# Packing the retention state of two images in 64 columns, and applying the convolution's masks in ScalarE's activations

### What is the reference?

```python
y = relu(batchnorm(einsum('oc,bchw->bohw', conv1_w, x) + conv1_b))     # x: 8 x 64 x 64 x 64
wdyn = einsum('ok,bkhw->bohw', conv2_w, y) + conv2_b                   # 9 taps for each pixel
h = einsum('bckhw,bkhw->bchw', unfold3x3(x), wdyn).reshape(8, 4096, 64)
h = concatenate([cls_tok, h], axis=1)
n = layernorm(h)
Q, K, V = xpos(n @ W_Q), xpos(n @ W_K, downscale=True), n @ W_V
h = h + einsum('bnm,bmv->bnv', einsum('bnd,bmd->bnm', Q, K) * D, V)    # D[n, m] = gamma**(n-m), n >= m
n = layernorm(h)
w = n @ wr + br                                                        # router
sel = top_k(w)                                                         # 2047 of 4097 tokens
out = h + n + zeros.at[sel].set(w[sel] * (gelu(n[sel] @ w1 + b1) @ w2 + b2))
```

### Which lines change?

The state of both images is kept in 64 columns, one image on partitions 0 to 63 and one on 64 to 127, so that VectorE carries it on with one instruction on 128 partitions for each chunk in place of two on 64. Its product with the queries becomes, for each slot, eight matmuls of 64 rows by 64 columns (`from_state`), issued ahead of the transposes and into two PSUM banks, which the output then accumulates on. The masks of the convolution go into ScalarE's scale and bias: three activations for each block, one for each class of columns, write `y3` directly, and VectorE's mask is gone. The last three convolution blocks of a looped pair move into the first three strips of the involution. The first half of the image after next is loaded during the feed-forward layer, and the last piece of a pair's result follows the next pair's first rotation as before, now written at the start of the retention.

```diff
-        P = sb("P", [128, PRING, 2, D])
+        P = sb("P", [128, PRING, D])
...
-        pv = ctx.enter_context(nc.psum_tensor("pv", [128, 512], fp32))
         pt = ctx.enter_context(nc.psum_tensor("pt", [128, 512], fp32))
-        ps = ctx.enter_context(nc.psum_tensor("ps", [128, 4, 512], fp32))
+        ps = ctx.enter_context(nc.psum_tensor("ps", [128, 5, 512], fp32))
+        pv = ps[:, 4, :]
+        retained = ps[:, 2:5:2, 0:128].rearrange("p u (c d) -> p u c d", c=2)
...
-            def load_image(j, buffers=(sq, sq)):
+            def load_image(j, halves=(0, 1)):
                 sp.wait_ge(s_ss, at((j[0], j[1] - 1), NORMS, LQ))
-                for n, dst in enumerate(buffers):
+                for n in halves:
+                    dst = yraw[:, 0, :, :] if n == 1 and pair(j) == 0 else sq
...
+                    if not is_last((j[0], j[1] + 1)):
+                        load_image((j[0], j[1] + 2), halves=(0,))
...
-                    load_image((j[0], j[1] + 1))
+                    load_image((j[0], j[1] + 1), halves=(1,) if pair(j) else (0, 1))
...
             def relus(j, ns=range(NCONV)):
                 for n in ns:
                     act.wait_ge(s_conv, at(j, NCONV, n + 1))
-                    act.wait_ge(s_y3, at(j, NCONV, n - 1))
-                    if n == 0:
-                        act.wait_ge(s_app, at(j, NG, 0))
-                    nc.scalar.activation(y_raw[:, n % 2, :], pa[:, n % 2, :], ACT.Relu,
-                                         bias=bns[:, 3:4], scale=bns[:, 2:3]).then_inc(s_yraw, 1)
+                    r0 = n * ROWS_PER_CONV
+                    src = pa[:, n % 2, :].rearrange("p (g w) -> p g w", w=WS)
+                    dst = y3[:, r0:r0 + ROWS_PER_CONV, :].rearrange("p h (b w) -> p (h b) w", w=WS)
+                    for rw in range(3):
+                        last = nc.scalar.activation(dst[:, :, rw:WS:3], src[:, :, rw:WS:3], ACT.Relu,
+                                                    bias=bn3[:, 1, rw:rw + 1], scale=bn3[:, 0, rw:rw + 1])
+                    last.then_inc(s_y3, 1)
...
-                    relus(j)
+                    relus(j, range(CONV_AHEAD))
...
+                        if norm2 and CONV_AHEAD + g < NCONV:
+                            relus(j, (CONV_AHEAD + g,))
...
-            def y3_mask(j, n):
-                dve.wait_ge(s_yraw, at(j, NCONV, n + 1))
-                r0 = n * ROWS_PER_CONV
-                nc.vector.tensor_tensor(
-                    y3[:, r0:r0 + ROWS_PER_CONV, :],
-                    y_raw[:, n % 2, :].rearrange("p (h w) -> p h w", w=W),
-                    const("ymask").unsqueeze(1).broadcast_to([128, ROWS_PER_CONV, W]),
-                    ALU.mult).then_inc(s_y3, 1)
...
-                if g == 0:
-                    dve.wait_ge(s_y3, at(j, NCONV, NCONV))
...
+            after(11)
+            nc.vector.tensor_tensor(bn3[:, :, :], const("ymask")[:, 0:3].unsqueeze(1).broadcast_to([128, 2, 3]),
+                                    bns[:, 2:4].unsqueeze(2).broadcast_to([128, 2, 3]),
+                                    ALU.mult).then_inc(s_bn3, 1)
...
-                for u in range(2):
-                    r = slice(64 * u, 64 * u + 64)
-                    last = nc.vector.tensor_copy(P[r, PRING - 1, u, :], P0[r, :])
-                last.then_inc(s_state, 1)
+                nc.vector.tensor_copy(P[:, PRING - 1, :], P0[:, :]).then_inc(s_state, 1)
...
                     ch = 2 * t + c
                     dve.wait_ge(s_state, at(j, CH + 1, ch + 1))
-                    for u in range(2):
-                        r = slice(64 * u, 64 * u + 64)
-                        last = nc.vector.scalar_tensor_tensor(P[r, ch % PRING, u, :], P[r, (ch - 1) % PRING, u, :],
-                                                              GAMMA ** 128.0, ps[r, 3, 64 * c:64 * c + 64],
-                                                              ALU.mult, ALU.add)
-                    last.then_inc(s_state, 1)
+                    nc.vector.scalar_tensor_tensor(P[:, ch % PRING, :], P[:, (ch - 1) % PRING, :], GAMMA ** 128.0,
+                                                   ps[:, 3, 64 * c:64 * c + 64], ALU.mult, ALU.add).then_inc(s_state, 1)
...
                 xs = X[:, :, 2 * t:2 * t + 2, :]
-                nc.vector.tensor_tensor(xs, ps[:, 2, 0:256].rearrange("p (c u d) -> p u c d", u=2, c=2), xs,
+                nc.vector.tensor_tensor(xs, retained, xs,
                                         ALU.add).then_inc(s_h2, 1)
...
-                    if not is_last(j) and k == NSLOT + 1:
-                        y3_mask((j[0], j[1] + 1), 0)
                     if 0 <= k - 3 < NSLOT:
                         add_residual(j, k - 3)
-                    if not is_last(j) and k > NSLOT:
-                        for n in ((1,), (2, 3))[k - NSLOT - 1]:
-                            y3_mask((j[0], j[1] + 1), n)
...
+                    if pair(j) > 0 and AHEAD + k < LR:
+                        result((j[0], j[1] - 1), AHEAD + k)
...
+            def result(j, r):
+                dve.wait_ge(s_yev, at(j, NQ, NQ // LR * (r + 1)))
+                nc.vector.tensor_tensor(piece(yraw, r), piece(yraw, r),
+                                        wsel[:, :, 1 + CP * r:1 + CP * r + CP].unsqueeze(3).broadcast_to([128, 2, CP, D]),
+                                        ALU.mult).then_inc(s_mul, 1)
+                dve.wait_ge(s_mul, at(j, LR, r + 1))
+                dve.wait_ge(s_base, at(j, LQ, r * LQ // LR + 1))
+                nc.vector.tensor_tensor(piece(yraw, r), piece(yraw, r), piece(base, r),
+                                        ALU.add).then_inc(s_fin, 1)
...
-                for n in range(4, NCONV):
-                    y3_mask(j, n)
-                    if n == 4:
-                        ln_var(jn, 1, 2)
+                ln_var(jn, 1, 2)
...
-                for r in range(LR):
-                    if more and r == LR - 1:
-                        rotate(nx, 0)
...
+                for r in range(AHEAD if more else LR):
+                    result(j, r)
+                if more:
+                    rotate(nx, 0)
...
-                for n in range(5 if looped else 0, NCONV):
-                    conv(j, n)
+                if not looped:
+                    for n in range(NCONV):
+                        conv(j, n)
+                    pe.wait_ge(s_y3, at(j, NCONV, NCONV))
                 pe.wait_ge(s_gen_w, 1)
-                pe.wait_ge(s_yraw, at(j, NCONV, NCONV))
...
+                        if looped and CONV_AHEAD + k < NCONV:
+                            conv(j, CONV_AHEAD + k)
...
+            def from_state(j, t):
+                pe.wait_ge(s_state, at(j, CH + 1, 2 * t + 2))
+                pe.wait_ge(s_h2, at(j, NSLOT, t))
+                for c in range(2):
+                    for hs in (slice(0, 64), slice(64, 128)):
+                        for u in range(2):
+                            us = slice(64 * u, 64 * u + 64)
+                            mm(retained[hs, u, c, :], QKT[us, t % QRING, c, 0, hs],
+                               P[us, (2 * t + c - 1) % PRING, :], start=(c == 0), stop=False)
             def output(j, t):
                 pe.wait_ge(s_ret, at(j, NSLOT, t + 1))
-                pe.wait_ge(s_state, at(j, CH + 1, 2 * t + 2))
-                pe.wait_ge(s_h2, at(j, NSLOT, t))
                 for c in range(2):
-                    for hs in (slice(0, 64), slice(64, 128)):
-                        mm(ps[hs, 2, 128 * c:128 * c + 128], QKT[:, t % QRING, c, 0, hs],
-                           P[:, (2 * t + c - 1) % PRING, :, :].rearrange("p u d -> p (u d)"),
-                           start=True, stop=False)
                     for u in range(2):
                         for hs in (slice(0, 64), slice(64, 128)):
-                            last = mm(ps[hs, 2, 128 * c + 64 * u:128 * c + 64 * u + 64],
-                                      RT[:, t % 2, u, c, hs],
-                                      V[:, t % VRING, c, 64 * u:64 * u + 64], start=False, stop=(u == 1))
+                            last = mm(retained[hs, u, c, :], RT[:, t % 2, u, c, hs],
+                                      V[:, t % VRING, c, 64 * u:64 * u + 64], start=False, stop=(c == 1))
                 last.then_inc(s_o, 1)
...
                         if k >= 2:
                             score(j, k - 2)
+                        if k >= 3:
+                            from_state(j, k - 3)
                         if k >= 1:
                             turn(j, k - 1)
                             keys_values(j, k - 1)
...
                         turn(j, k - 1)
                         score(j, k - 2)
+                        from_state(j, k - 3)
                         keys_values(j, k - 1)
                         output(j, k - 3)
                     if k == NSLOT + 1:
                         score(j, k - 2)
+                        from_state(j, k - 3)
```

(42 more changed lines are left out.)

### What does the profiler show before the change?

One profiled execution on the slowest core, in us unless ns is written; L12 is line 12 of the kernel. 1 busy time (PEld: TensorE's weight loads), 2 busy tenths in 40 slices (PEclk: granted clock), 3 DMA queues, 4 the chain that ended last, 5 costly groups with the idle time before them and its releaser, 6 DMA issues.

```text
span 741.5 us, 20982 instructions
## 1 busy us (share of the span) xinstructions
PE 603.1 (81%) x8312; PEld 464.1 (63%) x8312; DVE 574.4 (77%) x1413; ACT 326.3 (44%) x588; POOL 364.3 (49%) x255
## 2 busy tenths in 40 slices
PE   3991698889879898889888899888987979866785
PEld 2570477657757677647766677657765767654564
DVE  2547689997796789997776779998778689976777
ACT  3552332345556433355546523444565622224343
POOL 0004645779048145779139144779338244679200
PEclk9995699999999999999999989999999999998898
DMA  5325101001250421001160431001160410000005
GB/s 185 127 86 117 57 2 58 3 1 64 79 90 2 101 74 59 2 1 55 62 115 2 87 86 60 1 3 45 55 131 2 88 30 2 2 2 1 1 2 115
DMA packets 77669, 38.08 MB, mean 51 GB/s; under 512 B 69382, under 2 KB 76166, under 8 KB 76294
## 3 DMA queue, kind: packets, MB, share of 16 engines
q1 hardware_dynamic: 77314, 36.02, 19.0%
q10 hardware_dynamic: 260, 0.72, 0.3%
HBM read 19.95 MB, written 16.78 MB: 50 GB/s over the span
## 4 chain that ended last, share of the span: by engine, by line
PE 35%; DVE 31%; issue 15%; POOL 13%; DMA 3%; ACT 1%; POOLq 1%; SPq 0%; DVEq 0%; ACTq 0%
POOL st L455 7%; PE ps L1234 5%; DVE st L739 5%; PE ps L1252 4%; PE ps L1278 4%; PE pt L1288 4%; POOL xn L459 3%; PE pa L1267 3%; DVE P L957 3%; DVE scores L965 3%; DVE y L774 3%; DVE st L746 2%; PE ps L1299 2%; PE pa L1181 2%; PE pv L1224 2%
## 5 line engine op out<-in xcount | busy, mean ns | idle before, releaser
L482 POOL TENSOR_TENSOR qk<-terms 128x256 f32<-128x256 f32 x64 | 47.8, 748 | 156.8 <-DVE terms L924 155.4
L455 POOL TENSOR_TENSOR st<-st,half 128x16 f32<-128x16 f32 x32 | 96.0, 3003 | 30.0 <-DVE st L748 29.7
L633 ACT ACTIVATE V<-pa 128x256 f32<-128x256 f32 x64 | 24.5, 383 | 168.9 <-DVE terms L924 168.9
L676 ACT ACTIVATE terms<-ps,b1t 128x512 f32<-128x512 f32 x128 | 80.6, 683 | 33.8 <-PE ps L1392 33.8
L450 POOL TENSOR_TENSOR xn<-X,st 128x1024 f32<-128x1024 f32 x23 | 43.7, 1902 | 80.2 <-DVE st L741 80.1
L1267 PE MATMUL pa<-wproj,xT 64*128 64x192 f32 x512 | 63.0, 366 | 24.1 <-ACT V L633 22.6
L1425 PEld LDWEIGHTS pa<-w2t,terms 128*64 128x64 f32 x2048 | 75.8, 143 | 9.3 <-issue 0.8
L1425 PE MATMUL pa<-w2t,terms 128*64 128x64 f32 x2048 | 76.7, 228 | 0.0
L1392 PE MATMUL ps<-xT,w1t 64*128 64x256 f32 x512 | 76.2, 419 | 0.0
L789 DVE TENSOR_TENSOR taps<-ps,cst 126x320 f32<-126x320 f32 (+1 forms) x104 | 45.5, 478 | 32.1 <-PE ps L1234 31.8
L957 DVE SCALAR_TENSOR_TENSOR P<-P,ps 64x64 f32<-64x64 f32 x256 | 55.6, 217 | 18.9 <-PE ps L1299 14.7
(11 more groups left out here) (169 smaller groups left out, 1320.1 us busy)
## 6 DMA issues: line engine op xcount, KB each, us to landing
X<-h_scratch SPq DMA_DIRECT2D x32, 256.0 KB, 4.9
out_dram<-yraw SPq DMA_DIRECT2D x32, 256.0 KB
h_scratch<-strip SPq DMA_DIRECT2D x48, 160.0 KB, 1.8
sq<-in_x_dram SPq DMA_DIRECT2D x7, 1024.0 KB, 5.2
yraw<-in_x_dram SPq DMA_DIRECT2D x1, 1024.0 KB, 7.0
cos_t<-in_position_tables_dram SPq DMA_DIRECT2D x1, 1024.0 KB, 7.2
sin_t<-in_position_tables_dram SPq DMA_DIRECT2D x1, 1024.0 KB, 9.2
cst<-in_small_constants_dram ACTq DMA_DIRECT2D x1, 695.0 KB
```

Of the source, the lines that this page charges most:

```text
L455: nc.gpsimd.tensor_tensor(st[:, q, 4, :], st[:, q, 3, :], half[:, 0:2 * CQ], ALU.pow).then_inc(s_rstd, 1)
L676: nc.scalar.activation(hid[:, k % 2, h, :, :], ps[:, 2 * (k % 2):2 * (k % 2) + 2, 256 * h:256 * h + 256], ACT.Gelu_apprx_tanh, bias=b1t[:, ...
```

### How fast was the old version?

| | before |
|---|---|
| median of three runs | 743.72 us (742.78 to 749.27) |
| profiled execution: its time, its span | 743.27 us, 741.5 us |
| TensorE busy | 603.1 us, 81% |
| VectorE busy | 574.4 us, 77% |
| ScalarE busy | 326.3 us, 44% |
| GpSimd busy | 364.3 us, 49% |
| mean granted TensorE clock (share of full speed) | 0.949 |
| chain that ended last, by engine | PE 35%, DVE 31%, issue 15%, POOL 13%, DMA 3% |

### Did it help?

Run time went down by 4.4%.

The changed kernel takes 713.34 us (median of four runs, 712.09 to 714.9) against 746.33 us for the kernel before beside it (742.78 to 749.27): ratio 0.9561, 95% interval 0.9504 to 0.9618. The profiled executions took 743.27 us before and 713.59 us after.

The account below looks back on a forecast made before the run. Bounds: TensorE in retention slots without a layer-norm reduction, VectorE in those with one, and VectorE's convolution masks ahead of the involution. Sum: 743.7 - 15 (masks) - 1 (first image) - 3 (state), about 724.5 us; range 709 to 737.

Parts of the forecast that it names:

- the sum: Whole kernel: 743.7 less 15 for masks, 1 for the first image and 3 for the state, about 724.5 us.
- State update and product: Retention: update saves 2.3 us a pair, product costs 1.6; net about -0.7 us a pair, -3 over four.
- TensorE sets the period: Retention slots without a layer-norm reduction: TensorE sets the period, 3.54 us from one score to the next.
- The product in 64x64 tiles: Product with the state, sixteen 64-column passes: 0.7 instead of 0.4 us, less overlap; +0.15 us in eleven slots.
- Masks: Retention's end: masks leave VectorE and three convolutions enter the involution; net -5 us, three times -15.
- its two terms: Masks at the retention's end: 8 us earlier without them, +3.2 us for three convolutions inside the involution.
- First image: First image, convolution masks moved to ScalarE: gains about 1 us.
- The strongest way to a longer time: State products at 0.05 us a pass, +21 us; involution stalls leave 8 us of masks' gain: about 757; slower 0.06.

### Why the forecast held, and which term of it was wrong

The prediction was 724.5 us with a range of 709 to 737, faster; the kernel went from 746.3 to 713.3 us. Direction and range held; the gain was larger than the 19 us of the sum, and one term, that of the state, accounts for nearly all of the difference. That the range held nevertheless is owed to its width: for the state part the mechanism was wrong.

**Main cause.** There are two, of about equal weight. The first is the state part: put into the kernel before by itself it takes the time from 745.9 us (the median beside it) to 728.8, and taken out of the changed kernel it brings 713.3 us back to 733.1. What gains in it is the state update on VectorE, two instructions instead of four, because it shortens a loop through TensorE and VectorE that set the period of most of the retention's slots, and VectorE's own work in the others; the new place of the product with the state works against it. The second is the convolution's masks and blocks: with all of that part taken out, the image load included, the changed kernel takes 728.8 us, 15 us more.

**State update and product: 3 us predicted, 14.5 us in the trace.** The prediction took 2.3 us a pair off the five slots with a layer-norm reduction, where VectorE sets the period, and put 1.6 us on the others, because there TensorE would set it and gets a dearer product. In the trace the five fell by 0.57 us each, 2.9 us a pair. The eight others (plain slots) fell too, by 0.10 to 0.19 us each, 1.3 us a pair; the last two, at the retention's end, gave back 0.7 together.

The step that failed is "TensorE sets the period" of the plain slots. A plain slot was a loop through both engines: score, transposes and keys by values on TensorE (1.73 us), four state updates (0.96 us to the start of the mask), the mask of the scores (0.69 us), and 0.15 us behind its end the next score; 3.53 us in all. TensorE looked full beside it: the chain shows only 0.10 us between its projections and the next score. But its weight loads waited for 0.36 us ahead of that score. That the loop set the period is settled by runs in which TensorE does the same work. With the update put back into four instructions, on half the partitions each, the changed kernel takes 744.5 us, and plain slots go from 3.35 to 3.93. With the product moved out of the loop, behind keys by values, it takes 732.8 us with four instructions (plain slots 3.53 us) and 705.5 with two (3.27 us). The saving was also larger than read: 0.94 against 0.47 us is the time of the instructions, but from the first update to the mask it went from 0.96 to 0.40 us.

**The product in 64x64 tiles: +0.15 us a slot predicted.** On TensorE's own list this was near the mark. The sixteen passes of the new product take 0.39 us and the rest of the output 0.62, where the two together took 0.90 before. Where the product stands behind keys by values as before and the update takes four instructions, TensorE's idle time ahead of a plain slot's score is 0.26 us instead of 0.36. That 0.1 us cost no time, as the loop set the slot: the run took 732.8 us, like the changed kernel with the whole state part taken out (733.1). The Trainium skill says in "TensorEngine Tiling (Array Packing)", section Key Properties, that different tiles can load weights and multiply in parallel; sixteen 64x64 loads in 0.32 us beside sixteen 128x64 loads in 0.55 fit that, but each of them is half as large, which may be the reason as well, and no run here tells the two apart.

What the prediction left out is the place. The change put the product in front of the transposes, into the loop, and where the loop sets the slot this costs its 0.39 us: with four update instructions plain slots take 3.93 us with it in the loop and 3.53 with it behind. With two, the loop took 0.56 us less for the update and 0.39 more for the product, and plain slots gained 0.19 us at most. Moved behind keys by values, with nothing else but one wait, the product leaves a plain slot of 3.27 us whose chain stays on TensorE, and the kernel takes 705.5 us.

**Masks: -5 us a pair predicted, -4.9 us measured.** The net is right by luck: its two terms are both too large, and their errors cancel. The involution started 5.96 us earlier, not 8; VectorE, free of its masks, waited 3.1 us for TensorE's last two outputs, which the prediction did not count. The strips with the three convolution blocks inside them took 1.04 us more, not 3.2. Each of the two moves brings about half: with the masks on ScalarE but the three blocks ahead of the strips the kernel takes 719.9 us. There the strips take 32.8 us against 34.8 with the blocks inside, so that 3.2 us of convolution cost 2.0 us in them.

**First image: -1 us predicted, +2 us measured.** Its taps were first masked at 27.66 us before and at 29.68 after. Three activations for a block were estimated at 1.1 us and take 1.38, or 1.31 a block in a row, and in the first image nothing hides them. ScalarE there, before (ReLU alone, two blocks, behind a wait for TensorE) and after (the last seven blocks without a gap):

```profile
20.38 1.69 ACT L591 ACTIVATE taps<-pa,bns 128x512 f32<-128x512 f32 x2 [0.93 <-PE pa L1181]
```

```profile
18.94 9.20 ACT L598 ACTIVATE y<-pa,bn 128x192 f32<-128x192 f32 x21 [0.27 <-PE pa L1170]
```

The rest, 2.5 us less between involution and next retention, was not isolated, and the earlier image load was not run by itself; start and reload vary by some microseconds from run to run.

**The strongest way to a longer time**, small products at 0.05 us a pass in fifty slots that TensorE would set, did not come: a pass takes 0.39 / 16 = 0.024 us.

### What carries over to other kernels?

Where two engines are both nearly full, write down the loop that comes back to the same instruction of the next step, with every hand-over in it, before one engine's sum of work is called the limit. The chain alone can hide it: it names only the releaser that came last, here TensorE's projections, 0.05 us behind VectorE's mask. A gap that stays the same from step to step (0.15 us from mask to score), and idle weight loads, are the sign to look for. A saving inside that loop counts in every step until the next limit, here TensorE's own 3.27 us; new work belongs outside of it: the 64x64 products cost 0.39 us in front of the transposes and only TensorE's idle time behind them. Work put into a stretch that seems full can cost less than its duration: three blocks of 1.07 us lengthened the strips by 2.0 us.

### What did the runs show of the hardware?

VectorE's masks of the convolution took 0.69 us alone, but 2.63 and 2.51 us (at 320.31 and 323.20 us in the kernel before) when GpSimd multiplied its router products, and the like at the end of each of the first three retentions, also with the masks put back. GpSimd there, in the kernel before:

```profile
320.03 5.13 POOL L466 TENSOR_TENSOR yraw<-xn,wr_b 128x1024 f32<-128x1024 f32 x2
```

The residual between the two masks, which reads one operand from PSUM, took its usual 0.41 us meanwhile. The Trainium skill says in "SBUF — State Buffer", section "SBUF: two separate sides", that a VectorE instruction with two SBUF inputs and a GpSimd instruction that reads SBUF exclude each other for a whole instruction. These rows agree, others do not: in the same trace two more masks, done by 331.76 us, kept to 0.67 to 0.69 us while GpSimd was in one instruction of 3.28 us (from 329.65 us) that reads and writes sixteen columns. No run here tested the rule by itself. ScalarE's activations that now write the masked result (L598) keep to 0.55 to 0.60 us throughout.

Half the partitions save nothing: a state update took 217 ns on 64 partitions and 219 on 128. And an activation of 160 columns took 564 ns where one of 512 took 776, so that a block in three parts costs 1.38 us.
